# Identity products in two TensorE waits of the linear attention layer, in an eight-layer transformer kernel

**Trace summary.** The page is one execution under the profiler, slowest core; times in us unless marked ns, Lnnn a source line. Parts: engine busy times, 40 slices in busy tenths (PEclk is TensorE's granted clock), DMA queues, the critical chain, the costliest instruction groups (busy, mean ns, idle before and its releaser), DMA issues.

```text
span 375.3 us, 4846 instructions; the slowest of 8 cores (367.3 to 375.3 us)
## 1 busy us (share of the span) xinstructions
PE 316.6 (84%) x1555; PEld 212.4 (57%) x1555; DVE 229.8 (61%) x654; ACT 136.0 (36%) x356; POOL 98.2 (26%) x118
## 2 busy tenths in 40 slices
PE   0599789896899999998798789999988788459994
PEld 0498747555666656654453546656645575248770
DVE  5746475054875576754445478776648776656773
ACT  3345302133434423433101343434242684017651
POOL 1340400300221111100001422222214579005552
PEclk9999769998999999999989999999999999659997
DMA  7899994859868799998527699999999431910000
GB/s 195 214 300 340 324 327 164 145 146 233 239 157 252 154 235 224 292 267 344 181 79 236 219 219 222 260 298 308 336 278 356 134 127 12 193 22 2 2 0 29
DMA packets 26068, 75.65 MB, mean 202 GB/s; under 512 B 3326, under 2 KB 4122, under 8 KB 26036
## 3 DMA queue, kind: packets, MB, share of 16 engines
q1 hardware_dynamic: 19440, 59.54, 50.1%
q0 software_dynamic: 6080, 15.29, 22.0%
q10 hardware_dynamic: 516, 0.44, 0.4%
HBM read 78.61 MB, written 0.32 MB: 210 GB/s over the span
## 4 chain that ended last, share of the span: by engine, by line
PE 57%; DVE 21%; ACT 7%; issue 6%; DMA 5%; POOL 3%; DVEq 0%; ACTq 0%; POOLq 0%
PE bank L1359 11%; PE bank L1251 8%; DMA sb_weights<-in_a_w 4%; PE bank L1281 4%; PE bank L1320 4%; PE bank L725 3%; PE bank L1350 3%; PE bank L1289 2%; ACT sb_probsT L1869 2%; PE bank L965 2%; PE bank L261 2%; DVE sb_f_gate L1894 2%; PE bank L713 2%; DVE sb_weights_low L234 1%; PE bank L263 1%
## 5 line engine op out<-in xcount | busy, mean ns | idle before, releaser
L1359 PE MATMUL bank<-sb_weights,sb_heads 128*128 128x512 f32 x128 | 60.0, 596 | 2.7 <-DVE sb_heads L1219 0.9
L1251 PE MATMUL bank<-sb_weights,sb_x_normed_turned 128*128 128x512 f32 x88 | 40.7, 594 | 0.7 <-ACT sb_x_normed_turned L325 0.7
L998 POOL TENSOR_TENSOR sb_probs<-sb_probs,sb_a_rtotal 128x256 f32<-128x256 f32 (+1 forms) x16 | 10.8, 672 | 116.7 <-DVE sb_a_rtotal L1208 116.7
L234 DVE TENSOR_TENSOR sb_weights_low<-sb_weights,sb_weights_high 128x640 fp32r<-128x640 f32 (+3 forms) x28 | 32.2, 1180 | 4.5 <-ACT sb_weights_high L226 4.0
L1359 PEld LDWEIGHTS bank<-sb_weights,sb_heads 128*128 128x128 f32 x128 | 22.6, 191 | 21.4 <-issue 18.3
L234 POOL TENSOR_TENSOR sb_weights_low<-sb_weights,sb_weights_high 128x384 fp32r<-128x384 f32 (+2 forms) x18 | 23.8, 1348 | 14.2 <-ACT sb_weights_high L226 14.1
L226 ACT ACTIVATE sb_weights_high<-sb_weights 128x1024 fp32r<-128x1024 f32 (+2 forms) x28 | 26.4, 994 | 0.7 <-PE bank L263 0.7
L1920 PEld LDWEIGHTS bank<-sb_f_x_part,sb_wide_weights 128*128 128x128 bf16 x336 | 22.1, 106 | 7.4 <-issue 3.5
L1068 ACT ACTIVATE sb_qT<-bank 128x512 f32<-128x512 f32 x16 | 9.6, 597 | 41.9 <-PE bank L1289 41.9
L1920 PE MATMUL bank<-sb_f_x_part,sb_wide_weights 128*128 128x128 bf16 x336 | 23.2, 233 | 0.7 <-ACT sb_f_x_part L1858 0.7
L1251 PEld LDWEIGHTS bank<-sb_weights,sb_x_normed_turned 128*128 128x128 f32 x88 | 15.6, 190 | 13.9 <-issue 12.9
(11 more groups left out here) (299 smaller groups left out, 670.6 us busy)
## 6 DMA issues: line engine op xcount, KB each, us to landing
sb_weights<-in_a_w SPq DMA_DIRECT2D x72, 512.0 KB, 12.5
sb_wide_weights<-in_a_w SPq DMA_DIRECT2D x8, 512.0 KB, 12.6
sb_wide_weights<-in_f_down POOLq DMA_DIRECT2D x7, 512.0 KB, 15.1
sb_wide_weights<-f_minus_down_zeros POOLq DMA_DIRECT2D x7, 512.0 KB, 11.2
sb_wide_weights<-in_f_gate_up POOLq DMA_DIRECT2D x7, 512.0 KB, 13.7
sb_wide_weights<-f_minus_gate_up_zeros POOLq DMA_DIRECT2D x7, 512.0 KB, 10.2
sb_weights<-in_f_down SPq DMA_DIRECT2D x5, 512.0 KB, 5.0
sb_weights<-in_f_gate SPq DMA_DIRECT2D x4, 512.0 KB, 11.8
```

Source lines behind the costliest of these rows:

```text
L234: eng.tensor_tensor(self.lo[k % SPLIT][r, c], self.raw[n % RAW][r, c], self.hi[k % SPLIT][r, c].bitcast(F32), ALU.subtract).then_inc(self. ...
L1251: last = pe.matmul(q_ps[g][:, :], m.xT[:, k, :], w[:, i * D:(i + 1) * D], start=(k == 0), stop=(k == KT - 1))
L1359: last = pe.matmul(y_ps[:, :], o[:, h, :, :].rearrange("p b r -> p (b r)"), w[:, i * D:(i + 1) * D], start=(g == 0 and h == 0), stop=(g == ...
```

**Starting point.**

| what | value |
|---|---|
| median of 3 runs | 380.28 us (378.12 to 397.15) |
| profiled execution | 377.09 us, span of the slowest core 375.3 us |
| spans of the cores | 367.3 to 375.3 us |
| mean granted TensorE clock, die 0 / die 1 | 0.956 / 0.955 |
| PE, DVE, ACT, POOL busy | 84%, 61%, 36%, 26% of the span |

**Computes.**

```python
def _L3_xattn_ref(q, k, v):                       # 8 channels per head
    ...
    qh = jax.nn.softmax(qh, axis=3)
    kh = jax.nn.softmax(kh, axis=1)
    kvs = jnp.einsum('bnhd,bnhe->bhde', kh, vh)
    out = jnp.einsum('bnhd,bhde->bnhe', qh, kvs)
...
x = x + _L2_ffn_ref(_layernorm(x), ...)
x = x + _L3_xattn_ref(_layernorm(x), ctx_4096, ctx_4096)
x = x + _L3_ffn_ref(_layernorm(x), ...)           # silu(x@gate) * (x@up) @ down, 4-bit weights
```

**Modification.**

`keep_busy` issues products whose left operand is the identity and whose right operand is the turned context (128x512 f32), into bank 5, with no semaphore; nothing reads what they write. The linear layer's TensorE program calls it with 5 before its first wait, and with 4 after the turning of its result, before the wait for the normalised tokens.

```diff
+def keep_busy(m, pe, bank, times):
+
+    for _ in range(times):
+        pe.matmul(m.ps[bank][:, :], m.ident[:, :], m.ctxT_own[:, :, :].rearrange("p k t -> p (k t)"), start=True, stop=True)
...
     def tensor(pe):
 
+        keep_busy(m, pe, 5, 5)
         pe.wait_ge(s_eq, 1)
         pe.wait_ge(s_kvm, 2)
...
             last = pe.transpose(y_ps[:, k * P:(k + 1) * P], y[:, k, :, :].rearrange("p h e -> p (h e)"), m.ident[:, :])
         last.then_inc(s_y, 1)
+        keep_busy(m, pe, 5, 4)
         turn_tokens(m, pe, 7, 0)
```

**Predicted.** A chain through VectorE, ScalarE and TensorE was taken to bound the linear layer and the last layer's start; savings of 0.6, 0.35, 0.5 and 0.85 us sum to 2.3 us, centred at 377.2 us, range 374.0 to 380.8.

**After the run.** The edit saved 0.72% of the run time.

| what | before | changed |
|---|---|---|
| ratio of times, changed to before | | 0.9928, 95% interval 0.9902 to 0.9955 |
| lowest time of 20 runs | 376.97 us | 376.02 us |
| profiled execution | 377.09 us, span 375.3 us | 376.32 us, span 374.5 us |
| granted clock, die 0 / die 1 | 0.956 / 0.955 | 0.972 / 0.970 |

The kernel is faster by 0.7%, about 2.7 us of 380 (1.7 to 3.7 by the interval). The ratio leaves out runs in which a whole die was held at a lower clock; the medians of all 20 runs (380.74 and 383.52 us) hold such runs and say nothing of the change.

What follows compares the result with a forecast made beforehand.

Steps and rivals of the forecast that it cites:

- eight products with the masked heads and the turnings behind them: Linear layer: products shrink from 2.29 to about 1.15 us, of which about 0.6 us counts; second pair of turnings gives 0.35 us.
- four token turnings to the start of ScalarE's copy: Behind the second wait: the four token turnings go from 1.11 to about 0.6 us, saving 0.5 us.
- that copy to ScalarE's first scaling in the last layer: Last layer's start: 28 of the first 72 products precede ScalarE's start, so 28/72 of 2.2 us is saved, 0.85 us.
- The identity products fit: Five last about 4.6 us in the 4.94 us wait, four about 3.7 in the 4.27, about half a microsecond spare.
- Everything after 340 us already ran at full clock: Rest of the kernel after 340 us: already at full clock, paced by ScalarE, VectorE and GpSimd.
- The way to the slower side: Both waits: all nine identity products run at half clock, overrun by 0.9 and 2.5 us; kernel takes about 383.5 us.

**Why the prediction was right, and where a step of it missed.**

The forecast was a sum of 2.3 us (0.6%) less than before, by holding TensorE's clock at 2.4 GHz across two waits, and a time of 377.2 us. That time lies 0.8 us under the median of 380.28 us less the sum, an allowance for the scatter of the runs and no part of the mechanism. Measured was a ratio of 0.9928 (0.9902 to 0.9955), 2.7 us less by its centre, and 2.2 us less on the chain, from VectorE's addition of the gated layer's result to its last addition.

The cause is the clock. On the slowest core before, it fell to half in the first wait, at about 322.2 us, and came back only near 339 us; after, it was granted in full from 320 to 340 us on the slowest core. The short products behind the waits took little over half their time: 1.25 in place of 2.29 us for the eight with the masked heads, 0.66 in place of 1.11 us for the token turnings.

Step by step, slowest core before against slowest after:

| step | forecast | measured |
|---|---|---|
| eight products with the masked heads and the turnings behind them | 0.6 + 0.35 us | 0.98 us (from 324.04 to 328.02, and from 325.77 to 328.77) |
| four token turnings to the start of ScalarE's copy | 0.5 us | 0.46 us (from 332.26 to 333.41, and from 333.01 to 333.70) |
| that copy to ScalarE's first scaling in the last layer | 0.85 us | 0.65 us (from 333.41 to 337.32, and from 333.70 to 336.96) |
| from there to the last down product | none | none (32.66 us in both) |
| last down product | none | 0.41 us between these two cores, by chance |

- The identity products fit, as forecast. Five took 4.46 us and four 3.60 us, where 4.6 and 3.7 were put, and left 0.65 and 0.85 us of the waits. The eight products started 4.9 us behind VectorE's addition in both kernels, so nothing was delayed on the slowest core.
- One term of the sum was too large. The start of the last layer was put at 0.85 us, as 28/72 of the 2.2 us that its first 72 products would save if they ran back to back (4.5 us). They took 5.3 us in the changed kernel. At full clock TensorE waits there for the second and third bf16 part of the tokens. In the changed kernel VectorE wrote the third until 336.4 us and the four products behind it ended at 336.9, so ScalarE and VectorE set the pace and 0.65 us was left of 0.85.
- The step "Everything after 340 us already ran at full clock" failed for the last product. It follows idle times of 0.97 and 1.29 us, took 1.73 to 2.08 us on four of eight cores before and 1.67 to 2.05 us on three after, and was granted 0.50 on the slowest core before. So the 0.41 us between the two slowest cores is luck and no gain of the change. With an identity product added ahead of each of the last two down products it took 1.13 us on all eight, and the chain was 49.9 to 50.0 us on all; but with only the second group, and nothing added there, it was quick on all eight as well, so one execution does not settle that the added products do it.
- The way to the slower side (identity products that do not hold the clock) did not occur in either wait on seven cores. On the eighth the clock was half for some 3 us within the second group, which then took 5.25 us and delayed the turnings by about 0.6 us. The sum given for this way does not fit its words: two records of a like product took 2.08 us at half clock, so the ten of five products would last some 9 us and overrun the wait of 4.94 us by over 4 us. The 0.9 us put there stands only if the clock falls some 3 us into the wait.

Both groups are needed, and each earns its own part. With the first alone the chain was 51.0 us and the token turnings were back at 1.12 us on every core; with the second alone it was also 51.0 us and the eight products were back at 2.2 to 2.29 us; with neither 52.0, with both 49.9, each by the median of the cores with a quick last product. I had expected the second group alone to make the chain longer, since it starts at half clock; it did not, as the clock came back within it. With two products in each wait six cores ran the eight products at or near half clock and two at full; all eight had the token turnings back at 0.66 us, but on six the clock fell again in the first products of the last layer, and the median chain was 51.5 us.

What the experiments leave open: the difference between 2.2 us on the chain and 2.7 us in the ratio lies within the interval, and neither can be told from the other.

**What to carry to other kernels.**

Where a wait of TensorE of some 4 us stands ahead of a chain of short products, look at the granted clock behind it: here 2.1 us of 380 lay in products that ran at half clock, and unread products sized to fit the wait (by the duration of like ones in the trace, with half a microsecond left) gave it back. On seven of eight cores they cost nothing; on the eighth the clock fell within the second group, which ran over by 0.6 us. Judge such a change on the chain behind the wait, core by core, as the spans scatter by more than it brings. Before counting a saving on TensorE in full, ask what paces the stretch at full clock: of 2.3 us forecast, 0.2 fell to a VectorE and ScalarE chain.

**What the runs showed of the hardware.**

- The granted clock can fall after far shorter idle times than the four or five microseconds of the long waits: before the last product there were 0.97 and 1.29 us with a 1.12 us product between them, and the clock was lost there on 7 of 16 cores in the two kernels, and on 10 of 40 in the five that had nothing added there.
- It can fall with no long idle time at all. In the changed kernel on core 6 (timeline first, then stretches) the longest idle time since the first group had been 0.65 us, in three short waits between small products; the other seven cores went through the same and kept the clock:

```profile
326.41 5.25 PE L325 MATMUL bank<-sb_ctx_turned_own,sb_ident 128*128 128x512 f32 x8
```

```profile
324.00:326.00 2.00, 1.25 (x9) 0.79 (x7) 1.57 (x6) 0.00 (x0) 0.00 (x0) 1.00 1.07 213
326.00:328.00 2.00, 1.92 (x4) 1.00 (x5) 1.34 (x3) 0.00 (x0) 0.00 (x0) 0.57 1.06 211
328.00:330.00 2.00, 2.00 (x4) 0.86 (x3) 1.69 (x11) 0.00 (x0) 0.00 (x0) 0.57 0.40 78
330.00:332.00 2.00, 2.00 (x8) 0.88 (x6) 0.77 (x3) 0.00 (x0) 0.00 (x0) 1.00 0.00 0
```

- With equal programs and equal idle times (3.22 us, two products in each wait), two cores kept the clock through the eight products behind the wait and six lost it before or during them. The Trainium skill, "TensorE: Matmul & The Clock Gate", section "What's actually happening", says that the gate goes by how busy the array has been of late, over a window that runs freely and does not start with the kernel, so that the moment of a change varies. The split between the cores agrees with that; no run here shows the window itself.
